# Narrower broadcast of distances, equal node chunks, earlier selection masks and shorter stored rows in a graph layer

## The diff under test

Five things are changed.

- The broadcast loads of distances fill 51 partitions of each half of 64 instead of 64; ScalarE clears the buffer once at the start, since the others are read.
- Nodes are finished in 25 chunks of 500 on 125 partitions, instead of 24 of 512 and one of 212 on 53. Loads of them and all stores but the last are one transfer of 125 rows. The projection keeps its slices of 512. The third chunk from the end is finished inside the loop; two are left behind it, and the last takes the other bank.
- A compacted row is stored with 384 slots instead of 640; the shift by 256 moves 256 columns.
- The masks of the pieces are computed with their addresses. The ids are merged first, the distances after the sources have been sent to be turned.
- The loads of edge group 1 and of the weights are issued after slice 12 of the projection instead of ahead of it. The first store of distances goes out on SyncE behind the end of the projection, instead of on GpSimd.

```diff
-ROW_SLOTS = -(-EDGE_COLS // P) * P
+KEPT = 2 * P
+ROW_SLOTS = KEPT + P
...
-NODE_AFTER = (30, 42, 51, 58, 65, 71, 76, 81, 86, 91, 95, 99, 103, 107, 111, 114, 118, 121, 125, 128, 131, 134,
-              137, 139, 141)
-ENDING = CHUNKS - 3
+CHUNK_ROWS = 125
+CHUNK_NODES = CHUNK_ROWS * CHUNK
+CHUNKS = NODES // CHUNK_NODES
+NODE_AFTER = (30, 41, 50, 57, 64, 70, 75, 80, 85, 90, 94, 98, 102, 106, 109, 113,
+              116, 120, 123, 126, 129, 132, 135, 138, 141)
+LAST = CHUNKS - 1
...
-                    sp.dma_start(dist_bc[64 * half:64 * half + 64, parity, 0:macros, :],
-                                 v.rearrange("m t s -> m (t s)").partition_broadcast(64)).then_inc(loaded[parity], 16)
+                    sp.dma_start(dist_bc[64 * half:64 * half + RBF + 1, parity, 0:macros, :],
+                                 v.rearrange("m t s -> m (t s)").partition_broadcast(RBF + 1))\
+                      .then_inc(loaded[parity], 16)
...
-            sp.wait_ge(const_built, 1)
-            load_edges(1)
-            (eight loads of weights)
-            for i in range(CHUNKS):
+            for i in range(SLICES):
                 sp.wait_ge(proj_copied, i + 1)
...
+                if i == SLICES // 2:
+                    load_edges(1)
+                    load_weights()
...
             sp.sem_inc(proj_table, 1)
+            store_dist(0)
...
+            act.wait_ge(const_built, 1)
+            nc.scalar.activation(dist_bc[:, :, :, :].rearrange("p u m (a n) -> p (u m a) n", n=2 * P)
+                                 .rearrange("p (b a) n -> p b (a n)", a=2), zeros(2 * MACRO * 2 * P), ACT.Copy,
+                                 scale=0.0).then_inc(dist_cleared, 1)
...
-            pool.wait_ge(selected, 1)
-            nc.gpsimd.dma_start(tile_dist[0:GROUP_SIZES[0], :], row_dist[0:GROUP_SIZES[0], :])\
-              .then_inc(first_dist_stored, 16)
...
-            pe.wait_ge(main.added, MACRO * NODE_AFTER[CHUNKS - 2] + 1)
-            node_first(CHUNKS - 2)
             sum_tiles(MACROS - 1)
-            node_second(CHUNKS - 2)
+            node_second(LAST - 1)
             pe.wait_ge(main.added, MACRO * MACROS + 1)
-            node_first(CHUNKS - 1)
-            node_second(CHUNKS - 1)
+            node_first(LAST)
+            node_second(LAST)
...
-                keep = EDGE_COLS - s
+                keep = EDGE_COLS - s if s != KEPT else KEPT
...
-                step(V.tensor_scalar(pairs[:, :, 1], near_ids[:, :], 0, None, ALU.bitwise_or))
-                done(V.tensor_copy(pairs_f[:, :, 0], near_dist[:, g % 2, :]))
+                V.tensor_scalar(pairs[:, :, 1], near_ids[:, 0:ROW_SLOTS], 0, None, ALU.bitwise_or)
+                done(V.tensor_copy(pairs_f[:, :, 0], near_dist[:, g % 2, 0:ROW_SLOTS]))
...
-            def select_pieces(k):
+            def choose_pieces():
+                for c in range(2):
+                    V.tensor_scalar(from_next[c][:, :], iota_f[:, 0:P], splits[:, c + 1:c + 2], None, ALU.is_ge)
+                done(V.tensor_scalar(past_end[:, :], iota_f[:, 0:P], left[:, 0:1], FAR, ALU.is_ge, ALU.mult))
+
+            def select_ids(k):
                 dve.wait_ge(pieces_loaded, 48 * (k + 1))
                 for c in range(2):
-                    step(V.tensor_scalar(from_next[c][:, :], iota_f[:, 0:P], splits[:, c + 1:c + 2], None, ALU.is_ge))
-                step(V.tensor_scalar(row_a[:, :], iota_f[:, 0:P], left[:, 0:1], FAR, ALU.is_ge, ALU.mult))
-                settle()
+                    done(V.copy_predicated(pieces[0][:, :, 1], from_next[c][:, :], pieces[c + 1][:, :, 1]))
+
+            def select_dist(k):
                 for c in range(2):
-                    mask = from_next[c][:, :].rearrange("p (s c) -> p s c", c=1).to_broadcast([P, P, 2])
-                    done(V.copy_predicated(pieces[0][:, :, :], mask, pieces[c + 1][:, :, :]))
+                    done(V.copy_predicated(pieces[0][:, :, 0], from_next[c][:, :], pieces[c + 1][:, :, 0]))
...
-                select_pieces(0)
+                select_ids(0)
                 tables_src(main)
+                select_dist(0)
                 tables_angle(main)
...
             messages(main, m, m, m % SLOT_MACROS, 64 * (m // SLOT_MACROS + 1))
-            residual(ENDING)
             for t in range(MACRO):
                 add_tile(m, t, starts[t])
-            statistics(ENDING)
-            residual(CHUNKS - 2)
-            statistics(CHUNKS - 2)
-            roots(ENDING, 2)
-            residual(CHUNKS - 1)
-            statistics(CHUNKS - 1)
-            roots(CHUNKS - 1, 1)
-            normalise(CHUNKS - 1)
+            residual(LAST - 1)
+            statistics(LAST - 1)
+            roots(LAST - 2, 2)
+            residual(LAST)
+            statistics(LAST)
+            roots(LAST, 1)
+            normalise(LAST)
```

More of the change, by code:

```diff
@@ L98, in start_of, with slice_rows, in_parts, out_parts @@
     return GROUP_STARTS[k - 1] // MACRO - 3
-def chunk_nodes(i):
-    n = min(CHUNK_NODES, NODES - i % CHUNKS * CHUNK_NODES)
-    return n, n // CHUNK
+def slice_rows(i):
+    return min(SLICE_NODES, NODES - i * SLICE_NODES) // CHUNK
 def is_last(i):
[L109 to L121, removed]
+    return i % CHUNKS == LAST
+def in_parts(rows):
+    return [(0, rows)] if rows % 16 == 0 else [(0, rows // 16 * 16), (rows // 16 * 16, rows)]
+def out_parts(i):
+    return in_parts(CHUNK_ROWS) if is_last(i) else [(0, CHUNK_ROWS)]
+def slice_transfers(i):
+    return sum(len(in_parts(slice_rows(j))) for j in range(i % RING, i + 1, RING))
+def out_transfers(i):
+    return sum(len(out_parts(j)) for j in range(i % RING, i + 1, RING))
 def rooted(i):
@@ L150, in build, with rows_of, slice_of, chunk_of @@
         edge_rows = [a.rearrange("(r c) -> r c", c=EDGE_COLS) for a in (edge_weight, src, dst)]
-        def rows_of(table, i):
-            first, n = i % CHUNKS * CHUNK_NODES, chunk_nodes(i)[0]
-            return table[first:first + n, :].rearrange("(p j) f -> p (j f)", j=CHUNK)
+        def rows_of(table, first, rows):
+            return table[first:first + CHUNK * rows, :].rearrange("(p j) f -> p (j f)", j=CHUNK)
+        def slice_of(table, i):
+            return rows_of(table, i * SLICE_NODES, slice_rows(i))
+        def chunk_of(table, i):
+            return rows_of(table, i % CHUNKS * CHUNK_NODES, CHUNK_ROWS)
         def ring_of(i, lo, hi):
@@ L396, in store_dist, with load_x @@
                   .then_inc(dist_stored, 16)
-            def load_x(i, sems):
-                for lo, hi in parts_of(i):
-                    sp.dma_start(ring_of(i, lo, hi), rows_of(x, i)[lo:hi, :]).then_inc(sems[i % RING], 16)
+            def load_x(i):
+                for lo, hi in in_parts(slice_rows(i)):
+                    sp.dma_start(ring_of(i, lo, hi), slice_of(x, i)[lo:hi, :]).then_inc(x_loaded[i % RING], 16)
             def load_unit(unit, parity, loaded, macros=MACRO):
@@ L430, in _, with load_weights @@
-            for i in range(CHUNKS):
-                sp.wait_ge(proj_copied, i + 1)
[L432 to L438, removed]
+            def load_weights():
+                sp.wait_ge(const_built, 1)
+                sp.dma_start(fw2_sb[:, :], fw2).then_inc(weights_loaded, 16)
+                sp.dma_start(mw1_sb[:, :], mw1).then_inc(weights_loaded, 16)
+                sp.dma_start(mw2_sb[:, :], mw2).then_inc(weights_loaded, 16)
+                sp.dma_start(mb1_col[:, :], mb1.rearrange("(n a) -> n a", a=1)).then_inc(weights_loaded, 16)
+                for half in range(2):
+                    sp.dma_start(fw1_halves[64 * half:64 * half + RBF, half, :], fw1).then_inc(weights_loaded, 16)
+                    sp.dma_start(fw1_halves[64 * half + RBF:64 * half + RBF + 1, half, :],
+                                 fb1.rearrange("(a n) -> a n", a=1)).then_inc(weights_loaded, 16)
@@ new lines, in _ @@
+            for i in range(SLICES):
+                sp.wait_ge(proj_copied, i + 1)
+                for lo, hi in in_parts(slice_rows(i)):
+                    sp.dma_start(slice_of(proj, i)[lo:hi, :], ring_of(i, lo, hi)).then_inc(proj_stored[i % RING], 16)
+                if 2 <= i and i - 2 + RING < SLICES:
+                    sp.wait_ge(proj_stored[(i - 2) % RING], 16 * slice_transfers(i - 2))
+                    load_x(i - 2 + RING)
+                if i == SLICES // 2:
+                    load_edges(1)
+                    load_weights()
@@ L439, in _ @@
+            for i in range(SLICES - RING, SLICES):
+                sp.wait_ge(proj_stored[i % RING], 16 * slice_transfers(i))
             sp.sem_inc(proj_table, 1)
+            store_dist(0)
             def prepare(m):
@@ L457, in store_out @@
                     sp.wait_ge(node_normed, i + 1 - i // CHUNKS)
-                for lo, hi in parts_of(i):
-                    sp.dma_start(rows_of(out, i)[lo:hi, :], ring_of(i, lo, hi)).then_inc(out_stored[i % RING], 16)
+                for lo, hi in out_parts(i):
```

(88 more changed lines are left out.)

64 lines of the change are left out of this document (29 added, 35 removed).

## The computation

```python
rbf = jnp.exp(-(distances[:, None] - centers) ** 2 / (2.0 * width * width))      # 50 centers
cut = 0.5 * (jnp.cos(jnp.pi * distances / CUTOFF) + 1.0) * (distances <= CUTOFF)
W = (jax.nn.silu(rbf @ fw1 + fb1) @ fw2 + fb2) * cut[:, None]
messages = (h[src] @ pw + pb) * W
agg = jax.ops.segment_sum(messages, dst, num_segments=num_atoms)
y = h + (jax.nn.silu(agg @ mw1 + mb1) @ mw2 + mb2)
x = _layernorm(x + y, axis=-1)          # h is x
```

## Baseline

| what | value |
|---|---|
| profiled execution, its time | 826.1 us |
| its span | 824.4 us |
| granted TensorE clock, mean | 0.855 |
| TensorE busy | 606.3 us (74%) |
| GpSimd busy | 582.0 us (71%), 639 instructions |
| VectorE busy | 576.8 us (70%) |
| ScalarE busy | 356.7 us (43%) |
| DMA, first 60 us | 271 GB/s, share 0.83 |
| DMA, 100 to 200 us | 95 GB/s, share 0.38 |

### Profiler output for the unedited kernel

One profiled execution on the slowest core, in us unless ns is written; L12 is line 12 of the kernel. 1 busy time (PEld: TensorE's weight loads), 2 busy tenths in 40 slices (PEclk: granted clock), 3 DMA queues, 4 the chain that ended last, 5 costly groups with the idle time before them and its releaser, 6 DMA issues.

```text
span 824.4 us, 12094 instructions
## 1 busy us (share of the span) xinstructions
PE 606.3 (74%) x3572; PEld 522.1 (63%) x3572; DVE 576.8 (70%) x2138; ACT 356.7 (43%) x486; POOL 582.0 (71%) x639
## 2 busy tenths in 40 slices
PE   5956876686776768875867698667787777889673
PEld 5845666575666657764756586646676667777563
DVE  5948995577985476679846689985785555655566
ACT  4987333333323306041552334245223544654463
POOL 4027777777777777777777777777777777777770
PEclk9987788897888899788886799878888888989898
DMA  8974625431415334123437331416423453272231
GB/s 265 303 244 106 198 52 162 111 78 49 100 45 159 88 80 104 49 74 74 129 88 208 80 78 52 97 52 194 120 68 77 131 129 92 79 195 58 55 109 66
DMA packets 56911, 92.65 MB, mean 112 GB/s; under 512 B 12996, under 2 KB 32260, under 8 KB 56840
## 3 DMA queue, kind: packets, MB, share of 16 engines
q1 hardware_dynamic: 37576, 52.14, 22.2%
q0 software_dynamic: 19168, 39.68, 19.4%
q10 hardware_dynamic: 96, 0.00, 0.0%
HBM read 75.40 MB, written 16.37 MB: 111 GB/s over the span
## 4 chain that ended last, share of the span: by engine, by line
POOL 32%; PE 19%; issue 14%; ACT 13%; DVE 13%; DMA 6%; DVEq 1%; SPq 0%; ACTq 0%; POOLq 0%
POOL gathered L575 31%; PE ps_w L798 5%; PE ps_sum L807 5%; DMA gathered<-proj_rows,src_tab 4%; PE ps_h L789 3%; DVE message L1177 3%; DVE agg L1193 2%; ACT L679 2%; ACT L674 2%; ACT square L671 2%; ACT rbf L674 2%; PE ps_node L820 2%; PE ps_w L795 2%; DVE near_dist L998 2%; DMA x_ring<-in_x 1%
## 5 line engine op out<-in xcount | busy, mean ns | idle before, releaser
L575 POOL DMA_INDIRECT gathered<-proj_rows,src_tab x564 | 552.3, 979 | 174.6 <-issue 167.0
L807 PE MATMUL ps_sum<-member,message 128*128 128x64 f32 x1128 | 173.5, 305 | 108.5 <-DVE message L1177 108.2
L807 PEld LDWEIGHTS ps_sum<-member,message 128*128 128x128 f32 x1128 | 163.7, 223 | 119.3 <-DVE message L1177 119.2
L1177 DVE TENSOR_TENSOR message<-ps_w,gathered 128x512 f32<-128x512 f32 x141 | 97.5, 691 | 184.4 <-DMA gathered<-proj_rows,src_tab 99.4
L679 ACT ACTIVATE act_t<-ps_h 128x512 f32<-128x512 f32 x141 | 82.1, 595 | 278.1 <-PE ps_h L789 277.8
L798 PEld LDWEIGHTS ps_w<-fw_sb,act_t 128*128 128x128 f32 x1128 | 173.2, 219 | 23.3 <-issue 7.2
L1171 DVE TENSOR_SCALAR member<-iota_f,dst_tab,cut_tab 128x64 f32<-128x64 f32 x564 | 179.7, 329 | 0.9 <-issue 0.5
L789 PE MATMUL ps_h<-rbf,fw_halves 128*128 128x256 f32 x564 | 176.6, 443 | 4.1 <-ACT rbf L674 4.1
L798 PE MATMUL ps_w<-fw_sb,act_t 128*128 128x128 f32 x1128 | 170.5, 301 | 0.0
L1193 DVE TENSOR_TENSOR agg<-agg,ps_sum 128x64 f32 x564 | 121.6, 216 | 21.4 <-PE ps_sum L807 10.6
L789 PEld LDWEIGHTS ps_h<-rbf,fw_halves 128*128 128x128 f32 x564 | 113.9, 220 | 27.9 <-issue 16.6
(11 more groups left out here) (154 smaller groups left out, 485.9 us busy)
## 6 DMA issues: line engine op xcount, KB each, us to landing
dist_bc<-tile_dist SPq DMA_DIRECT2D x70, 256.0 KB, 4.8
x_ring<-in_x SPq DMA_DIRECT2D x48, 256.0 KB, 5.1
gathered<-proj_rows,src_tab POOLq DMA_INDIRECT x564
proj_rows<-x_ring SPq DMA_DIRECT2D x24, 256.0 KB, 4.0
out_nodes<-x_ring SPq DMA_DIRECT2D x24, 256.0 KB, 3.3
pair_rows<-pairs SPq DMA_DIRECT2D x4, 640.0 KB, 3.4
near_dist<-in_edge_weight SPq DMA_DIRECT2D x5, 312.5 KB, 4.8
src_in<-in_src SPq DMA_DIRECT2D x5, 312.5 KB, 5.1
```

Of the source, the lines that this page charges most:

```text
L575: nc.gpsimd.indirect_dma_start(out=gathered[:, slot, :], out_offset=None, in_=proj, in_offset=bass.IndirectOffsetOnAxis(ap=table[:, c:c + ...
L807: last = nc.tensor.matmul(ps_sum[m % 2][:, WINDOW * t:WINDOW * (t + 1)], message[:, m % 2, t * P:(t + 1) * P], member[:, m % 2, t, :], sta ...
L1177: V.tensor_tensor(message[:, n % 2, :], ps_w[n % 2][:, :], gathered[:, MACRO * slot:MACRO * (slot + 1), :].rearrange("p t f -> p (t f)"), ...
```

## Expected

GpSimd's gathers were taken to bound the kernel, the time being start, stream length and tail. With start -2, length -0 to -1 and tail -1, it was summed as 825.7 - 3 = 822.7 us, range 819.5 to 826.0.

## On the chip

New time over old: 1.0122, so slower.

The changed kernel takes 835.17 us, the median of 6 runs (833.76 to 835.42), against 824.44 us for the kernel before in 6 runs (823.59 to 826.39). The ratio is 1.0122, with a 95% interval of 1.0109 to 1.0135. It is slower by about 10 us, where 3 us less were forecast. The profiled execution of the changed kernel took 838.5 us, 3.3 us more than the median, and that of the kernel before 826.1 us, 1.7 us more than its median; so the differences between the two traces add up to more than the 10 us.

A forecast was written before the change was run, and what follows sets the result against it.

The forecast's parts named there:

- GpSimd's gathers set the pace: Main loop: GpSimd's 564 gathers at 979 ns each bound the kernel, hardly ever waiting for a free slot.
- a saving inside the loop: Distance loads and VectorE work in the loop: savings there shorten none of start, stream length and tail directly.
- length of the stream: Gathers from first to last: still 564, counted at -0 to -1 us from less VectorE work beside them.
- The start: First gather: at about 58 us instead of 59.98, counted as -2 us, limited by the projected table's landing.
- The shorter path on VectorE: Before the source table: masks leave, merge halved, distances moved behind, shorter row work; 3 to 4 us in all.
- The tail: Behind the last adds: 1.3 us of chunk 22 statistics go into the loop, larger last chunk; -1 us.
- The way to the other side: Transfers of 51 and 125 partitions on fewer engines, stalled projection, table at 62 us: 828 us; chance of slower 0.11.

## Looking back

### Why the prediction was wrong

**The main cause.** The node chunks of 125 rows were loaded and stored in single transfers. Such a transfer had 4.6 packets in flight and took 2.87 us, where 128 rows had 10.5 and took 1.09 us. With all of them split into 112 and 13 rows, and nothing else, the kernel took 828.75 us instead of 835.17 us: from the ratios to the kernel before, 7.0 us (give or take 2) of the 10 us lost. It acts in two places. Inside the loop gathers land late beside the node transfers, and a product needs all their rows. Near the end three stores and a load of nodes were issued within 5 us, and their packets moved from 783.2 to 794.4 us without a pause, 4.5 at once. The product of the fifth macro from the end started 6.9 us after the last of its gathers was issued (786.23 to 793.10 us), and 3.2 us after in the kernel before. With the loop's transfers alone split, and issued as closely as in the changed kernel, the packets were over at 787.9 us, the product started 3.3 us behind its last gather's issue and the kernel took 831.3 us. Whether unsplit transfers would have done no harm had they been issued further apart was not tried. And behind the loop the stores of the last three chunks run into one another, their packets from 827.0 to 834.7 us without a pause, so that 7.0 us pass from the last normalisation to the end instead of 3.4 us. Splitting the last three stores alone brought this to 3.3 us and the kernel to 833.56 us, a gain of 1.8 us that is barely clear of the noise.

**Where the extra time of one execution lies.** The profiled spans, 836.8 and 824.4 us, differ by 12.4 us, more than the medians do, since the changed kernel's profiled execution was 3.3 us slower than its median. Start of the gather stream: +3.6. Its length from first to last start: 742.6 against 743.4, -0.8. The late gather, 6.9 against 3.2 us: +3.7. From that product to the last one, 23.0 against 20.9 us: +2.1. From there to the end of the last normalisation, 13.6 against 13.4 us: +0.2. The last stores, 7.0 against 3.4 us: +3.6. Together 12.4.

**That GpSimd's gathers set the pace** was right: the stream is as long as before. That a saving inside the loop therefore gains nothing was right too. The failed step is what was made of it, that the time is start, length of the stream, and a tail that only VectorE's list of work sets. The unsplit transfers of 125 rows had no term in that sum, and cost 7.0 us. The tail begins with the landing of the last gathers, and what delays a landing there isn't hidden by the slots any more.

**The start, forecast 2 us sooner, came 3.65 us later** in the profiled execution (63.63 against 59.98 us), and 1.3 to 3.65 us later over five executions with the same order of loads. The gathers waited for the projected table, as was seen, but the table was counted on at 57.2 us, and the loads in mid-projection were to push it back by one or two microseconds only. For 5.9 us SyncE issued nothing for the nodes, TensorE then waited 10.2 us for slices instead of 4.8 us, and the last table stores were issued until 62.01 us instead of 54.68 us. With the loads ahead of the projection again the stream began at 59.4 us and the kernel took 832.24 us, 2.6 us better by the ratios, with an uncertainty of 2.7 us. So the later start is shown, and its share of the total is not shown apart from noise.

**The shorter path on VectorE** was counted as 3 to 4 us. Taking one word instead of two in the predicated copies did not halve them: two copies of 128x128 take 0.92 us, and two of 128x256 took 0.93 us, so splitting the merge doubled it. And the distances did not leave the path, since VectorE works in its written order and takes the turned sources only behind the distances and angles. With the loads ahead of the projection, distance loads on 64 partitions and node transfers split, the sources were turned at 54.9 us and taken at 58.15 us, 5.09 us behind the pieces, against 4.85 us before. Of the 3 to 4 us, 0.8 came (58.15 against 58.91 us).

**The tail, forecast 1 us shorter,** did not shrink. The residual and the statistics of chunk 22 did leave the place behind the last product, but in the profiled execution they run from 811.14 to 813.14 us, in an almost unbroken row of VectorE's work between the last two products, so that they moved within the tail and not out of it. From the last product to the last chunk's residual it is 8.6 us (816.14 to 824.71), as before 8.4 us (807.57 to 815.94). There the clock that was granted to TensorE differs: it averaged 1.00, the level of 2.4 GHz, in the 8 us from 807 us before, and 0.79 in the 8 us from 816 us after, and one group of eight matmuls of a chunk takes 1.92 us at 818.73 us against 1.04 us at 822.61 us. In the kernel with the distance loads on 64 partitions the clock was 1.00 there in the profiled execution, and the same stretch took 7.2 us. So in that execution a gain of 1.2 us is there. In five of the seven profiled executions of the changed kernel and its variants, the changed kernel's own among them, it took 8.5 to 8.7 us; that the lower clock alone took the gain back is likely and not shown. But even with the loop's transfers split it is 18.3 us from the last gather's start to the end of the last normalisation, against 17.6 us before.

**The way to the other side that was named is the one that happened:** transfers of 51 and 125 partitions spread over fewer engines, and a projected table that is done only at 62 us because the loads stall it. Its time, 828 us, and its chance of about a tenth were too small. Its start was right, since the first gather lay at 61.3 to 63.6 us in five executions; the cost of the node transfers in the loop and at the end, the largest part, was left at the words that gathers land later. The 51-partition loads were named with them, and show no cost: widening them alone left the kernel at 836.02 us. Their packets took 8.48 us, 2.6 at once, instead of 3.30 us, 11.0 at once.

**What stays open.** With the node transfers split, the distance loads on 64 partitions and the loads ahead of the projection, all together, the kernel took 827.17 us, 0.22% more than the kernel before (interval 0.04% to 0.4%). The equal chunks with their new positions, the 384 slots and the early masks were never undone, so which of them costs this is not known. The trace offers one reason, which was not tried: chunk 22 is now activated right ahead of the last radial functions on ScalarE, which sat idle for 10.8 us before it, and in the changed kernel and its variants 21.4 to 24.5 us pass from the product of the fifth macro from the end to the last product, against 20.9 us before. The granted clock is another: it averaged 0.67 and 0.56 from 790 to 800 and from 800 to 808 us, against 0.84 and 0.99 in the kernel before.

The Trainium skill, "DMA: Bandwidth & Descriptors", section "Why a DMA increments its semaphore by 16 and not by 1", has the rule for the width of a transfer, the largest divisor up to 16 of the outer sizes. It fits both narrow widths seen here (125 rows, 4.6 packets in flight; 51 partitions, 2.6).

### What to carry to other kernels

Before a tile's height is changed to make chunks equal, look at how many transfers' packets are in flight at once: 125 rows in one transfer took 2.6 times as long as 128, and two transfers of 112 and 13 repaired it (1.12 us for both). Narrow transfers cost nothing that showed here while their data had slack, as the distance loads did. They were paid for near the end, where several in a row delayed the landing of gathers and where the last stores queued behind one another. A sum of waits is no price: the products' waits for gathers stayed at 142.9 us, against 99.4 us in the kernel before, when 8.2 of the 10 us lost were regained. Moving work ahead in one engine's list takes it off a path only if the instruction that the others wait for also moves ahead of it.

### What the runs showed of the hardware

- A predicated copy that takes every second word of 128 pairs takes the same time as one over all 256 words: 0.92 us for two, against 0.93 us.
- With unchanged instructions up to the first gather, its start lay at 61.3, 61.7, 62.1, 63.5 and 63.6 us in five profiled executions with the loads in mid-projection, and at 59.2 and 59.4 us in the two with the loads ahead of it.
- A group of eight matmuls of a node chunk took 1.92 us where the granted clock was at its lower level (0.5, 1.2 GHz), and 1.04 us where it was at the upper one (1.0, 2.4 GHz).
- Node packets of unsplit 125-row transfers, issued one close after another, stayed at 4.5 in flight for 11.2 us (500 packets), and a product waited 6.9 us from its last gather's issue; split into 112 and 13 rows they were over within 6.7 us, and it waited 3.3 us.
- The time of a run exceeded its span by 1.7 us in the kernels before and after, by 1.8 to 2.1 us in the one with the loop's node transfers split, and by 2.0 to 3.0 us in the two with all of them split. Why was not looked into.
